# A Flamingo-style block on one core: edge tiles of the attention scores in two parts, and a new order of work behind the last attention unit

**Trace summary.** How to read it: one execution, slowest core, us unless ns; L and a number is a source line. 1 busy time by engine, 2 the same in 40 slices (tenths; PEclk the granted TensorE clock), 3 DMA queues, 4 the chain that set the end, 5 groups by cost and what they waited for, 6 DMA issues and landing times. The chain is left out here.

```text
span 659.0 us, 10489 instructions
## 1 busy us (share of the span) xinstructions
PE 582.8 (88%) x3232; PEld 457.9 (69%) x3232; DVE 420.6 (64%) x872; ACT 290.7 (44%) x549; POOL 197.3 (30%) x187
## 2 busy tenths in 40 slices
PE   3637888889869896988969999999999999999997
PEld 3526655556546664654658888888888888888886
DVE  5497658764887659655755757657475674756454
ACT  3444596446844494637604234242243423334222
POOL 4183035300560036100022432323233242342333
PEclk9777998899999899979979999999999999999999
DMA  5882425333442526272221220212203122031220
GB/s 172 182 223 75 109 59 146 71 98 85 109 106 72 126 50 158 45 244 55 50 101 33 71 81 11 97 64 81 80 0 106 54 81 80 1 112 48 88 75 32
DMA packets 43585, 58.13 MB, mean 88 GB/s; under 512 B 8448, under 2 KB 25856, under 8 KB 43520
## 3 DMA queue, kind: packets, MB, share of 16 engines
q1 hardware_dynamic: 42592, 56.16, 31.1%
q10 hardware_dynamic: 960, 1.57, 1.0%
HBM read 33.13 MB, written 6.11 MB: 60 GB/s over the span
## 5 line engine op out<-in xcount | busy, mean ns | idle before, releaser
L1257 POOL TENSOR_TENSOR hl<-sg,hh 128x512 fp32r<-128x512 f32 x72 | 93.6, 1301 | 219.2 <-ACT hh L1302 219.2
L581 ACT ACTIVATE ex<-sT 128x512 f32<-128x512 f32 (+1 forms) x160 | 92.5, 593 | 95.6 <-PE sT L998 74.3
L1296 ACT ACTIVATE sg<-pg 128x512 f32<-128x512 f32 x72 | 43.1, 598 | 181.6 <-PE pu L1590 181.5
L1605 PE MATMUL py<-split,hh 128*128 128x256 f32 x576 | 113.9, 282 | 0.0
L683 DVE TENSOR_REDUCE mx<-smax 128x2 f32<-128x308 f32 x187 | 81.5, 473 | 32.6 <-PE smax L953 31.5
L1605 PEld LDWEIGHTS py<-split,hh 128*128 128x128 f32 x576 | 93.4, 189 | 3.4 <-POOL hl L1257 0.3
L1590 PE MATMUL pu<-x2h,split 128*128 128x512 f32 x288 | 90.6, 396 | 0.0
L1590 PE MATMUL pg<-x2h,split 128*128 128x512 f32 x288 | 90.3, 395 | 0.0
L1605 PE MATMUL py<-split,hl 128*128 128x256 f32 x288 | 80.7, 282 | 0.0
L1590 PEld LDWEIGHTS pu<-x2h,split 128*128 128x128 f32 x288 | 54.1, 188 | 13.1
L1435 DVE TENSOR_TENSOR sg<-cwb,sg 128x512 f32<-128x512 f32 x64 | 56.9, 890 | 9.4 <-DMA cwb<-cwt_d 6.8
(11 more groups left out here) (163 smaller groups left out, 962.7 us busy)
## 6 DMA issues: line engine op xcount, KB each, us to landing
cwb<-cwt_d SPq DMA_DIRECT2D x64, 256.0 KB, 3.4
qs<-qh SPq DMA_DIRECT2D x56, 128.0 KB, 2.5
ks<-km SPq DMA_DIRECT2D x16, 231.0 KB, 3.4
qs<-ql SPq DMA_DIRECT2D x28, 128.0 KB, 2.6
at<-rden_d SPq DMA_DIRECT2D x56, 64.0 KB, 2.3
out<-x SPq DMA_DIRECT2D x7, 512.0 KB, 4.4
wx<-in_wx SPq DMA_DIRECT2D x9, 384.0 KB, 7.0
x<-in_x SPq DMA_DIRECT2D x3, 1024.0 KB, 13.5
```

Of the source, the lines that this page charges most:

```text
L581: nc.scalar.activation(ex[:, g % 2, i % 5, q0:HALF], ST[i % 2][:, q0:HALF], ACT.Exp).then_inc(exp_s, 1)
L1257: nc.gpsimd.tensor_tensor(hl[:, i % R, :], sg[:, i % R, :], hh[:, i % R, :], ALU.subtract).then_inc(hl_done, 1)
L1296: nc.scalar.activation(sg[:, i % R, :], PG[i % RG][:], ACT.Silu).then_inc(sg_s, 1)
L1605: return nc.tensor.matmul(PY[j // 2][:, (j % 2) * D:(j % 2 + 1) * D], ha[:, i % R, j * P:(j + 1) * P], wa[:, e, 2 * C * I:XW], start=first ...
```

**Timings so far.**

| | us |
|---|---|
| time, median of 3 runs (lowest, highest) | 659.81 (657.97, 660.20) |
| the profiled execution, its own time | 660.77 |
| its span in the profile | 659.0 |
| TensorE matmul busy | 582.8 (88%) |
| VectorE busy | 420.6 (64%) |
| ScalarE busy | 290.7 (44%) |
| GpSimd busy | 197.3 (30%) |

**Task.**

```python
# per layer norm, heads H=16, HD=16, MAX_DIST=4
scores = einsum('bhqd,bhkd->bhqk', qh, kh)                 # qh already / sqrt(HD)
d = clip(arange(Ql)[:, None] - arange(Kl)[None, :], -4, 4) + 4
scores = scores + einsum('bhqd,dr->bhqr', qh, p_params)[:, :, arange(Ql)[:, None], d]
scores = where(arange(Ql)[:, None] >= arange(Kl)[None, :], scores, -1e30)
x = x + tanh(g_xattn) * (softmax(scores) @ vh merged over heads @ Wo.T)

h = layernorm(x)
s = sigmoid(h @ gate_w.T); s_c = s + correction_bias      # 8 experts in 4 groups of 2
# the best 2 groups by the sum of s_c, then the best 4 experts in them by s_c
cw = 2.5 * s[chosen] / sum(s[chosen])
y = sum_e cw_e * ((silu(h @ Wg_e) * (h @ Wu_e)) @ Wd_e) + shared expert
x = x + tanh(g_ffn) * y
```

**Patch.** The work on the edge tiles is cut into two parts by stacks. The table `d0` is made in two halves, and tile 0 is added to and maximised in two halves. Before the first step only the first four stacks have their maxima subtracted; the second half of tile 1's maxima goes to VectorE at step 5 of the h = 0 unit (in the first unit the second half of tile 0 as well), and GpSimd subtracts the last four stacks behind that (`late_stacks`); TensorE waits for them at step 10. At the start of the kernel tile 1 comes ahead of tile 0. GpSimd makes both tables ahead of any subtraction. The residual sums of an h = 0 unit move from the end of the next unit to the start of the one after it. The reciprocals go from step 9 to step 7, the division in the last h = 0 unit from step 19 to steps 13 and 14, and the keys' way out goes behind the loads of the divisors. In the seam the loads of the last divisors are shared by two queues, the routing weights are stored ahead of them, the division is ahead of the layer norm's statistics, the weight splits of experts 5 to 8 are behind the last residual and the next normalisation, and half of one gate-and-up product stands ahead of the last projection. Not shown below: names of semaphores, and helpers that only move.

```diff
-        return (p // (2 * NG)) + 2 * (p % 2)
+        return 1 - p // (2 * NG) + 2 * (p % 2)
...
+    def half_stacks(part):
+
+        return slice(part * NSTK // 2, (part + 1) * NSTK // 2)
...
+    def divisor_loads(eng, u, js):
+
+        for j in js:
+            for k in range(2):
+                eng.dma_start(outputs(u)[32 * j + HD * k:32 * j + HD * (k + 1), :, :].rearrange("p g n -> p (g n)"),
+                              rden_d[j:j + 1, 2 * k * HALF:2 * (k + 1) * HALF].broadcast_to([HD, 2 * HALF]))\
+                    .then_inc(rden_in, 16)
...
+            sp.wait_ge(rden_s, u + 1)
+            sp.dma_start(rden_d.rearrange("j (p n) -> (j p) n", p=32), dent[:]).then_inc(rden_out, 16)
+            if last:
+                store_routing()
+            sp.wait_ge(rden_out, 16 * (u + 1))
+            divisor_loads(sp, u, range(2) if last else range(4))
             if new_keys is not None:
                 keys_out(new_keys)
-            sp.wait_ge(rden_s, u + 1)
-            sp.dma_start(rden_d.rearrange("j (p n) -> (j p) n", p=32), dent[:]).then_inc(rden_out, 16)
-            sp.wait_ge(rden_out, 16 * (u + 1))
-            for j in range(4):
-                for k in range(2):
-                    sp.dma_start(outputs(u)[32 * j + HD * k:32 * j + HD * (k + 1), :, :].rearrange("p g n -> p (g n)"),
-                                 rden_d[j:j + 1, 2 * k * HALF:2 * (k + 1) * HALF].broadcast_to([HD, 2 * HALF]))\
-                        .then_inc(rden_in, 16)
-            if new_keys is not None:
                 keys_in(new_keys)
...
+        divisors(2 * B - 1, 1, last=True)
...
-                pool.wait_ge(sadd_s, 4 * b + 2)
...
+        def table(i, heads):
+
+            dt, band, width = ((d0, "band0", P), (d1, "band1", 32))[i]
+            many = heads.stop - heads.start
+            nc.gpsimd.tensor_tensor(
+                dt[:, heads, :].rearrange("p h (a r) -> p h a r", r=4),
+                relr[:, heads, :].unsqueeze(2).broadcast_to([P, many, width // 4, 4]),
+                con(band).rearrange("p (a r) -> p a r", r=4).unsqueeze(1).broadcast_to([P, many, width // 4, 4]),
+                ALU.mult).then_inc(d_s, 1)
+
+        def tables(b, start):
+
+            for o, i in enumerate((1, 0) if start else (0, 1)):
+                n = 6 * b + 3 * o
+                pool.wait_ge(sx_s, 16 * b + 8 * (o + 1))
+                if o == 0 and not start:
+                    pool.wait_ge(sadd0_s, 4 * b)
+                    pool.wait_ge(sadd1_s, 3 * b)
+                if not (o == 0 and start):
+                    pool.wait_ge(d_s, 4 * b + 2 * o)
                 pool.nop().then_inc(waited, 1)
...
-                nc.gpsimd.tensor_tensor(
-                    dt[:].rearrange("p h (a r) -> p h a r", r=4),
-                    relr[:].unsqueeze(2).broadcast_to([P, H, width // 4, 4]),
-                    con(band).rearrange("p (a r) -> p a r", r=4).unsqueeze(1).broadcast_to([P, H, width // 4, 4]),
-                    ALU.mult).then_inc(d_s, 1)
-                if i == 0 and not start:
-                    subtract0()
-
-            pool.wait_ge(d_s, 3 * b + 2)
-            nc.gpsimd.tensor_tensor(d1[:], d1[:], con("causal1").unsqueeze(1).broadcast_to([P, H, 32]),
-                                    ALU.add).then_inc(d_s, 1)
-            if start:
-                subtract0()
-
-        def tile1_rest(b):
-
-            keys = sx[:, 1, :, 0:PAIR].rearrange("p s (j k) -> p s j k", j=2)
-            largest = mx[:, 1, :].rearrange("p (j s) -> p s j", j=2).unsqueeze(3)
-            pool.wait_ge(sadd_s, 4 * b + 4)
+                if i == 0:
+                    table(0, slice(0, H // 2))
+                    if not start:
+                        table(0, slice(H // 2, H))
+                else:
+                    table(1, slice(0, H))
+                    pool.wait_ge(d_s, 4 * b + (1 if start else 3))
+                    nc.gpsimd.tensor_tensor(d1[:], d1[:], con("causal1").unsqueeze(1).broadcast_to([P, H, 32]),
+                                            ALU.add).then_inc(d_s, 1)
...
+        def stacks(i, part):
+
+            half = half_stacks(part)
+            keys = sx[:, i, half, 0:PAIR].rearrange("p s (j k) -> p s j k", j=2)
+            return keys, mx[:, i, :].rearrange("p (j s) -> p s j", j=2)[:, half].unsqueeze(3)
+
+        def whole_keys(i, part, done):
+            keys, largest = stacks(i, part)
+            nc.gpsimd.tensor_tensor(keys[:, :, :, 0:P], keys[:, :, :, 0:P],
+                                    largest.broadcast_to([P, NSTK // 2, 2, P]), ALU.subtract).then_inc(done, 1)
+
+        def early_stacks(b):
+
+            pool.wait_ge(sadd1_s, 3 * b + 1)
+            pool.wait_ge(sadd0_s, 4 * b + 2)
             pool.nop().then_inc(waited, 1)
-            nc.gpsimd.tensor_tensor(tp[:, :, 0:K1].rearrange("p (s j) k -> p s j k", j=2), keys[:, :, :, P:KL],
-                                    largest.broadcast_to([P, NSTK, 2, K1]), ALU.subtract).then_inc(tp_s, 1)
-            half = slice(NSTK // 2, NSTK)
-            nc.gpsimd.tensor_tensor(keys[:, half, :, 0:P], keys[:, half, :, 0:P],
-                                    largest[:, half].broadcast_to([P, NSTK // 2, 2, P]), ALU.subtract).then_inc(tp_s, 1)
+            whole_keys(0, 0, sub0_s)
+            short_keys(b, 0)
+
+        def short_keys(b, part):
+
+            pool.wait_ge(sadd1_s, 3 * b + 2 + part)
+            pool.nop().then_inc(waited, 1)
+            keys, largest = stacks(1, part)
+            heads = slice(part * H // 2, (part + 1) * H // 2)
+            nc.gpsimd.tensor_tensor(tp[:, heads, 0:K1].rearrange("p (s j) k -> p s j k", j=2), keys[:, :, :, P:KL],
+                                    largest.broadcast_to([P, NSTK // 2, 2, K1]), ALU.subtract).then_inc(tp_s, 1)
+
+        def late_stacks(b, ahead):
+
+            if ahead:
+                pool.wait_ge(xn_s, TU * (2 * b + 3))
+            pool.wait_ge(sadd0_s, 4 * (b + 1))
+            pool.wait_ge(sadd1_s, 3 * (b + 1))
+            pool.nop().then_inc(waited, 1)
+            for i in range(2):
+                whole_keys(i, 1, late_s)
+            short_keys(b, 1)
...
+            if h == 0:
+                late_stacks(b, ahead)
             if h == 1 and ahead:
-                near(b + 1, False)
-                tile1_rest(b + 1)
+                tables(b + 1, False)
+                early_stacks(b + 1)
...
-        near(0, True)
-        tile1_rest(0)
+        tables(0, True)
+        early_stacks(0)
+        table(0, slice(H // 2, H))
...
+                        act.wait_ge(late_s, 2 * (b + 1))
...
+        def last_divisors():
+            act.wait_ge(rden_out, 16 * 2 * B)
+            divisor_loads(act, 2 * B - 1, range(2, 4))
+
+        return last_divisors
...
-        def tile1(b, part):
...
+        def tile0(b, part, start=False):
+
+            half = half_stacks(part)
+            keys = sx[:, 0, half, 0:PAIR].rearrange("p s (j k) -> p s j k", j=2)[:, :, :, 0:P]
+            dve.wait_ge(d_s, 4 * b + (3 if start else 1) + part)
+            nc.vector.tensor_tensor(keys, keys, by_stack(d0[:])[:, half], ALU.add).then_inc(sadd0_s, 1)
+            dve.wait_ge(sadd0_s, 4 * b + 2 * part + 1)
+            nc.vector.reduce_max(largest(0, half), keys, AX_X).then_inc(sadd0_s, 1)
+
+        def tile1_add(b, start=False):
             keys = sx[:, 1, :, 0:PAIR].rearrange("p s (j k) -> p s j k", j=2)
-            if part == 0:
-                dve.wait_ge(d_s, 3 * b + 3)
-                nc.vector.tensor_tensor(keys[:, :, :, P - DIST:KL], keys[:, :, :, P - DIST:KL],
-                                        by_stack(d1[:, :, 0:K1 + DIST]), ALU.add).then_inc(sadd_s, 1)
-            elif part == 1:
-                dve.wait_ge(sadd_s, 4 * b + 3)
-                nc.vector.reduce_max(mx[:, 1, :].rearrange("p (j s) -> p s j", j=2), keys, AX_X).then_inc(sadd_s, 1)
-            else:
-                dve.wait_ge(sadd_s, 4 * b + 4)
-                half = slice(0, NSTK // 2)
-                nc.vector.tensor_tensor(keys[:, half, :, 0:P], keys[:, half, :, 0:P],
-                                        over(mx[:, 1, :], P)[:, half], ALU.subtract).then_inc(sub_s, 1)
+            dve.wait_ge(d_s, 4 * b + (2 if start else 4))
+            nc.vector.tensor_tensor(keys[:, :, :, P - DIST:KL], keys[:, :, :, P - DIST:KL],
+                                    by_stack(d1[:, :, 0:K1 + DIST]), ALU.add).then_inc(sadd1_s, 1)
+
+        def tile1_max(b, part):
+            half = half_stacks(part)
+            dve.wait_ge(sadd1_s, 3 * b + 1)
+            nc.vector.reduce_max(largest(1, half), sx[:, 1, half, 0:PAIR].rearrange("p s (j k) -> p s j k", j=2), AX_X)\
+                .then_inc(sadd1_s, 1)
...
+        def tile1_subtract(b):
+            half = half_stacks(0)
+            keys = sx[:, 1, half, 0:PAIR].rearrange("p s (j k) -> p s j k", j=2)[:, :, :, 0:P]
+            dve.wait_ge(sadd1_s, 3 * b + 2)
```

(129 more changed lines are left out.)

**Effect.** Faster: a run takes 3.3% less time than it did.

The changed kernel takes 638.5 us (median; 637.0 to 638.7), the kernel before beside it 660.0 us: a ratio of 0.967, 95% interval 0.9644 to 0.9696. The spans of the two profiled executions differ by 23.8 us: the same 3232 matmuls keep TensorE busy 573.6 us and not 582.8, at a mean granted clock of 0.978 and not 0.958, and its idle time is 14.6 us shorter.

A forecast was written before the change was run, and what follows sets the result against it. TensorE, almost always busy behind 344 us, was taken as the bound, with only its idle time in attention and seam movable. Terms of -5.5, -2, -3.5 and -5 us summed to -16, discounted to 647 us, range 641 to 655.

The forecast's parts named there:

- the boundary term: At the three batch boundaries: shorter chain and faster matmuls, less 1.2 us for the late half, about -5.5 us in all.
- The wait at the boundary ends: Ahead of a batch's first scores: chain 2.3 us shorter, ending the 2.0 us wait, plus 1 us from faster matmuls.
- The price of the late part in the middle units: Late half from step 5, 1.4 us on VectorE then two 1.91 us GpSimd subtractions: costs 1.2 us a boundary.
- The start: At the kernel's start: roughly 3.3 us leave the chain, the heavier late part gives some 1.3 us back, -2 us.
- The last division: Last h = 0 unit: 2.31 us wait goes, sixteen matmuls of 6.41 us come nearer to 3.62 us, -3.5 us.
- The seam: Ahead of the last projection: 5.46 us idle closed, 6.66 us projection shrinks towards 3.62, weight splits cost 2 us, -5 us.
- The discount: Whole kernel: the -16 us sum is cut, since gains lean on faster matmuls and late parts can open new waits.

**Why the prediction was right in direction and too small.**

The main cause of the measured 21.5 us is the cut of the edge tiles' work in two halves, of which only the first stands ahead of a batch's first scores. With all edge work put back as before, and everything else changed, the kernel took 652.4 us, 0.9886 of the kernel before; the ratios 0.967 and 0.9886 leave 2.2%, about 14 us, to the edge work. Between those two traces, 15.2 us apart, 10.4 us lie in the three stretches made of the second unit of a batch (h = 1) and the boundary behind it, 1.7 in the start with the first unit, and 3.0 in unit 6, the last first unit (h = 0) of a batch, where the clock differed. Each of the three stretches got 3.5 us shorter against the kernel before (35.25 to 31.75 us at the third), and with the edge work put back none of it was left. The cut does this without the new order of GpSimd's work: with tile 0's first half subtracted ahead of table `d1` again, as before, the kernel took 637.8 us.

The forecast's terms summed to -16 us. By the trace the same places gave: boundaries with the h = 1 units -10.6 (forecast -5.5), start and first unit +0.3 (-2), the two middle h = 0 units -5.4 (no term), the last division -3.3 (-3.5), the seam -4.7 (-5). The step that failed is the boundary term, which counted only the wait ahead of the first scores and charged the late half 1.2 us, and beside it the missing term for the middle units.

- **The wait at the boundary ends: right.** The forecast had the chain 2.3 us shorter and the 2.0 us wait gone. The waits of TensorE fell from 6.1 us for three boundaries to 0.5. At the third boundary the stretch from the last transposed maxima to the first scores went from 6.52 to 4.18 us. One more us a boundary was forecast for matmuls that run faster behind a shorter gap; that isn't borne out. In the first 6 us of the next unit the granted clock was 1.00 before and after at two boundaries; at the third it went from 0.73 to 1.00, but four kernels that kept the wait had 1.00 there too.
- **The price of the late part in the middle units: wrong.** It was put at 1.2 us a boundary. In the two middle h = 0 units TensorE never waited for it: they took 34.87 and 33.52 us with it, and 35.08 and 33.45 without. VectorE's 1.43 us fall where it had idled, and the two subtractions (3.78 us) run on a GpSimd that has little else to do there. In the last such unit alone TensorE stood 1.07 us at step 10.
- **The inside of the h = 1 units: the step that the prediction lacked.** It priced only what stands at the boundary. Before, GpSimd's whole subtraction (3.64 us) overlapped a division on VectorE, which took 2.39 us instead of 0.68, and TensorE waited 1.82 to 1.94 us for the maxima behind it. Moving only that subtraction behind the next table took the wait to 0.34 us, so the collision is shown to be its cause. In the changed kernel the wait is gone too, and the second and third of these units reach their last transposed maxima 1.15 us sooner. (The first does so 2.3 us sooner, but there the kernel before was busy 1.3 us longer at a lower clock.) The Trainium skill ("SBUF — State Buffer", section "SBUF: two separate sides") says that VectorE and GpSimd share a pair of ports as an exclusive lock, for the whole instruction; the traces agree, as the division ended 0.55 us behind the subtraction, close to its own 0.68. The move by itself made the kernel 0.3% slower, since the whole subtraction then blocked a 0.24 us scaling for 3.01 us at the boundary. Cut in half it delays nothing that TensorE waits for, in either order. Getting the table in halves had no part in it: with the table in one piece the kernel took 639.7 us, and the units the same to 0.1 us.
- **The start: wrong.** A gain of 2 us was forecast; the first scores came 3.57 us sooner and the first unit gave back 3.82. The second halves of both tiles fall to VectorE at step 5 there, and TensorE waited 1.44 us for a maximum and 0.58 us for a split input behind them. Its idle time in this unit grew by 1.9 us (2.9 to 4.8) and its busy time by 1.9 (27.3 to 29.2). Three more kernels with this start gave back 2.2 us in that unit, with 27.0 to 27.4 us busy, so the second half of the 3.82 is the clock. How much the start itself gains is not well measured: with it the first scores came at 48.2 to 51.2 us in four kernels, with the old start at 51.1 to 54.2 us in five.
- **The middle h = 0 units: missed.** The diff moved the reciprocals to step 7 and the keys' way out behind the divisors, and the prediction gave that no term. The two units got 3.09 and 2.33 us shorter, and 2.88 and 2.40 us of that stay with the edge work put back. With the reciprocals alone the queue still stood at the keys' way out, and TensorE's wait was 2.77 us against 2.50 before; with both it was 1.03. The queue's order alone was not run. In time the two edits together gave 0.45% (0.17 to 0.73%), about 3 us; TensorE's idle time in the two units fell by 2.4 us in the changed kernel, and the rest of their gain is busy time, the clock's (table below).
- **The last division: the size came out, the reason didn't; that is luck.** Forecast was -3.5 us, for a closed gap of 2.31 us and faster matmuls behind it; the stretch got 3.31 us shorter. But the division, earlier now, waited 1.06 us for its divisors inside the unit and TensorE 1.60 us for the maximum behind it, besides the 1.07 us for the late part, so its idle time grew by 0.6 us. The whole gain is the clock: the same matmuls took 24.08 us and not 28.03. With only the reciprocals moved in the kernel before, the 2.31 us gap stayed, the sixteen matmuls behind it took 3.72 us instead of 6.41, and the stretch was 27.8 us long, nearly as in the changed kernel. So the gap did not decide the clock.
- **The seam: right by the trace.** The forecast of -5 us stands against -4.70. The 5.46 us gap became 0.79 us and the projection 3.72 us long; up to the first down product behind it (344.37 us before, 317.92 after) 7.35 us were gained, and the splits and the layer norm ahead of TensorE's next transposes gave 2.65 back (2 were priced). With the seam put back the trace showed a 5.61 us gap again and was 4.0 us longer from the first gate matmul on; the ratios of the times show 1.4 us, with intervals that overlap, so the times do not confirm the size.
- **The discount: wrong.** The sum of -16 was cut to -13, for fear of new waits. The sum was itself too small, as the missed gains inside the units outweighed the start.

How much inside the h = 0 units is the clock can be read from TensorE's idle and busy time, as the matmuls are the same:

| stretch | idle before, us | idle changed | busy before, us | busy changed | granted clock |
|---|---|---|---|---|---|
| unit 2 | 4.90 | 3.28 | 33.06 | 31.59 | 0.91, 0.95 |
| unit 4 | 4.24 | 3.45 | 31.61 | 30.07 | 0.95, 1.00 |
| unit 6 and the last division | 3.14 | 3.78 | 28.03 | 24.08 | 0.84, 1.00 |

Of the 8.7 us that these three got shorter, 7.0 are matmuls that ran faster and 1.8 are idle time. The h = 1 stretches are another matter: in the second and third TensorE was busy 28.7 to 28.8 us in both kernels, and all of the 3.5 us is idle time. What stays open is why the clock fell in one kernel and not in another. With the first subtraction put back ahead of table `d1`, unit 2 took 33.48 us, unit 4 34.65 and unit 6 29.46, against 34.87, 33.52 and 27.86 in the changed kernel, with nearly the same idle time in each. Each kernel has one trace, and no run set the clock by itself.

**What to carry to other kernels.**

When work is cut and its second half put behind the first consumer, price the late half against the idle time of its engines in that place, and look for what the large piece was blocking: of the 3.5 us that the cut gave at the second and third boundary, 2.3 came from the shorter chain ahead of the first scores, and 1.2 inside the unit, where a GpSimd instruction no longer held VectorE. Look through a trace for instructions of one shape with two durations, as 2.39 and 0.68 us here; they show a collision that no list of waits names. Split the difference of two traces into TensorE's idle and busy time, stage by stage, before giving it a cause: 9.2 of the 23.8 us here are the same matmuls at a higher clock. And in a queue with waits in program order, as with the reciprocals here, moving a producer earlier does nothing until the entry ahead of its transfer is moved too.

**What the runs showed of the hardware.**

Same instruction, same wait ahead, two levels of the clock. The windows of three kernels from the end of unit 6 to the first scores of unit 7 (the row ends with TensorE's granted clock, the DMA share and GB/s): before, with the reciprocals alone at step 7, and changed.

```profile
284.90:293.90 9.00, 6.70 (x21) 5.31 (x21) 2.74 (x4) 1.82 (x4) 0.00 (x0) 0.62 0.94 349
```

```profile
285.00:291.20 6.20, 3.88 (x19) 3.29 (x20) 2.74 (x4) 1.83 (x4) 0.00 (x0) 1.00 0.98 355
```

```profile
271.10:274.80 3.70, 3.70 (x20) 3.31 (x21) 1.45 (x2) 1.79 (x4) 0.00 (x0) 1.00 1.02 401
```

The first two kernels both idle for 2.31 us ahead of the projection, and one has it at 1.00 of 2.4 GHz, the other mostly at 1.2 GHz. With the edge work put back the drop came ahead of the projection instead: 278.0 to 286.2 us of that trace ran at 0.61. In the four kernels whose clock stood at 1.00 in the whole stretch of unit 6, TensorE was busy 24.0 to 24.1 us there; in the five with a mean of 0.84 to 0.94 it was busy 25.7 to 28.0, so a lower clock cost 1.6 to 4.0 us. Four kernels had the 2.3 us gap ahead of the projection and the clock fell in three of them; five did not have it and the clock fell in two. The gap does not settle it.

A scaling of 32 columns with one tensor operand took 3.01 us while a 3.63 us subtraction ran on GpSimd: it isn't only operations with two tensor operands that are held. The price of a collision came out the same each time. A VectorE operation that began beside one of GpSimd's ended 0.55 us behind it for the division (0.68 us alone), 1.08 us for the addition (1.22 alone) and 0.04 us for the scaling (0.24 alone), at all three boundaries: it takes what is left of GpSimd's instruction and then its own time, less 0.1 to 0.2 us. And GpSimd can be the one that waits: its half subtraction took 1.91 us in the changed kernel and 2.73 us where VectorE's addition (231.33 us, 1.22 us long) had begun just ahead of it.
